# Turning the rounded GELU rows with a transposing DMA instead of TensorE

### What does this kernel compute?

```python
def act_quant(x):
    scale = 127.0 / jnp.clip(jnp.max(jnp.abs(x), axis=-1, keepdims=True), 1e-05)
    q = jnp.clip(jnp.round(x * scale), -128.0, 127.0) / scale
    return x + jax.lax.stop_gradient(q - x)

def bitlinear(x, w, b):
    xq = act_quant(rmsnorm(x))
    wq = weight_quant(w)              # -1, 0 or 1, times one scale
    return jnp.einsum('bsd,fd->bsf', xq, wq) + b

h = bitlinear(x, w1, b1)              # 1024 -> 4096
h = jax.nn.gelu(h, approximate=False)
return bitlinear(h, w2, b2)           # 4096 -> 1024
# around it: x = x + layernorm(attention(layernorm(x))), then x = x + layernorm(ffn(x))
```

### Which lines change?

The 32 transposes on TensorE and the four ACT evictions from PSUM go. Instead ACT takes the 1536 off in place, in four passes of 1024 columns over `gq`, reading float16 and writing bfloat16 to the same bytes, after GELU chunks 0 to 3. Then SP issues one DMA that transposes the whole 128x4096 tile (1 MB) from `gq` into `gT`. The DMA waits for the four passes (`gC`) and for the product that last read that `gT` buffer (`fR`). TensorE waits for the DMA (`gL`) before its first `pF` matmul, and DVE waits for it before it writes the next `gq`. `uq` stays on TensorE. In SP's program the load of `xb` moves behind the transposing DMA and the store.

```diff
@@ sync_prog
+            def turn_g(q):
+                sp.wait_ge(SM["gC"], 4 * q + 4)
+                if q >= 2:
+                    sp.wait_ge(SM["fR"], q - 1)
+                sp.dma_start_transpose(out=gT[q % 2][:], in_=gq[:].bitcast(BF16)).then_inc(SM["gL"], 16)
+
             for it in range(-1, nt + 3):
-                if it + 2 < nt and it >= 0:
-                    load_xb(it + 2)
+                a, q = it - 3, it - 1
                 if it + 3 < nt and it >= 0:
                     load_o(it + 3)
-                a = it - 3
+                if 0 <= q < nt:
+                    turn_g(q)
                 if 0 <= a < nt:
                     sp.wait_ge(SM["oR"], a + 1)
                     sp.dma_start(out=rows(dout, a), in_=fb[a % 2][:]).then_inc(SM["oSt%d" % (a % 2)], 16)
+                if it + 2 < nt and it >= 0:
+                    load_xb(it + 2)
@@ tensor_prog
-            def turn_g(q, part):
-                t.wait_ge(SM["gR"], q + 1)
-                t.wait_ge(SM["gXE"], fill[0])
-                for k in range(8):
-                    k0 = 1024 * part + 128 * k
-                    ins = t.transpose(pG[:, k, :], gq[:, k0:k0 + 128], idh[:])
-                ins.then_inc(SM["gX"], 1)
-                fill[0] += 1
...
                     if 0 <= c < nt:
                         if ch == 0:
-                            t.wait_ge(SM["gXE"], fills_to(it))
+                            t.wait_ge(SM["gL"], 16 * c + 16)
...
-                    if 0 <= q < nt and 3 <= ch < 7:
-                        turn_g(q, ch - 3)
@@ scalar_prog
-            def evac_g(q, part):
-                s.wait_ge(SM["gX"], fill[0] + 1)
-                if q >= 2:
-                    s.wait_ge(SM["fR"], q - 1)
-                s.activation(gT[q % 2][:, 8 * part:8 * part + 8, :], pG[:], ACT.Identity,
-                             bias=mmag[:, 0:1]).then_inc(SM["gXE"], 1)
-                fill[0] += 1
+            def centre_g(q, part):
+                if part == 0:
+                    s.wait_ge(SM["gR"], q + 1)
+                piece = gq[:, 1024 * part:1024 * part + 1024]
+                s.activation(piece.bitcast(BF16), piece, ACT.Identity, bias=mmag[:, 0:1]).then_inc(SM["gC"], 1)
...
-                    if 0 <= q < nt and 3 <= c < 7:
-                        evac_g(q, c - 3)
+                    if 0 <= q < nt and c < 4:
+                        centre_g(q, c)
@@ vector_prog, g_quant(b)
                 if b >= 1:
-                    v.wait_ge(SM["gX"], fills_to(b + 1) - (1 if b + 1 < nt else 0))
+                    v.wait_ge(SM["gL"], 16 * b)
```

More of the change, by code:

```diff
@@ L159, in build_program @@
         names += ["vR%d" % i for i in range(4)]
-        names += ["mvR", "rsR", "tNm", "tX", "tE", "gX", "gXE", "pjR", "qkE", "vE", "sR", "dS", "eP", "nD", "tD", "avR",
+        names += ["mvR", "rsR", "tNm", "tX", "tE", "pjR", "qkE", "vE", "sR", "dS", "eP", "nD", "tD", "avR",
                   "oE", "oF", "aA", "totR", "meanR", "mS", "wrR", "w8R", "onesR"]
@@ L163, in build_program @@
         names += ["xbL0", "xbL1", "oSt0", "oSt1"]
-        names += ["yR", "hR", "fR", "yE", "hE", "fE", "gE", "zE", "dY", "dZ", "dF", "aZ", "sQ", "uR", "gR",
+        names += ["yR", "hR", "fR", "yE", "hE", "fE", "gE", "zE", "dY", "dZ", "dF", "aZ", "sQ", "uR", "gR", "uX", "uE", "gC", "gL",
                   "oR", "pRy", "pRz", "pRg", "pRf", "vO", "gO", "sO"]
@@ L168, in build_program @@
             SM[name] = ctx.enter_context(nc.semaphore(name))
-        def fills_to(it):
-            return 4 * min(max(it - 1, 0), nt) + min(max(it + 1, 0), nt)
         def w_src(q):
@@ L430, in tensor_prog @@
             t.wait_ge(SM["woL"], 16)
-            fill = [0]
             def turn_u(y):
                 t.wait_ge(SM["uR"], y + 1)
-                if fill[0]:
-                    t.wait_ge(SM["gXE"], fill[0])
+                if y >= 1:
+                    t.wait_ge(SM["uE"], y)
                 for k in range(8):
                     ins = t.transpose(pG[:, k, :], uq[:, 128 * k:128 * k + 128], idh[:])
-                ins.then_inc(SM["gX"], 1)
-                fill[0] += 1
-            def turn_g(q, part):
-                t.wait_ge(SM["gR"], q + 1)
-                t.wait_ge(SM["gXE"], fill[0])
-                for k in range(8):
-                    k0 = 1024 * part + 128 * k
-                    ins = t.transpose(pG[:, k, :], gq[:, k0:k0 + 128], idh[:])
-                ins.then_inc(SM["gX"], 1)
-                fill[0] += 1
+                ins.then_inc(SM["uX"], 1)
             for it in range(-1, nt + 3):
-                y, b, c, q = it + 1, it, it - 2, it - 1
+                y, b, c = it + 1, it, it - 2
                 if y < nt:
@@ L466, in tensor_prog @@
                         if ch == 0:
-                            t.wait_ge(SM["gXE"], fills_to(it))
+                            t.wait_ge(SM["uE"], b + 1)
                             if b == 0:
@@ L595, in scalar_prog @@
             s.wait_ge(SM["oF"], 16 * nst)
-            fill = [0]
             def evac_u(y):
-                s.wait_ge(SM["gX"], fill[0] + 1)
+                s.wait_ge(SM["uX"], y + 1)
                 if y >= 2:
                     s.wait_ge(SM["hR"], 8 * (y - 1))
-                s.activation(uT[y % 2][:], pG[:], ACT.Identity, bias=mmag[:, 0:1]).then_inc(SM["gXE"], 1)
-                fill[0] += 1
-            def evac_g(q, part):
-                s.wait_ge(SM["gX"], fill[0] + 1)
-                if q >= 2:
-                    s.wait_ge(SM["fR"], q - 1)
-                s.activation(gT[q % 2][:, 8 * part:8 * part + 8, :], pG[:], ACT.Identity,
-                             bias=mmag[:, 0:1]).then_inc(SM["gXE"], 1)
-                fill[0] += 1
+                s.activation(uT[y % 2][:], pG[:], ACT.Identity, bias=mmag[:, 0:1]).then_inc(SM["uE"], 1)
+            def centre_g(q, part):
[3 more added lines that the diff above has]
+                s.activation(piece.bitcast(BF16), piece, ACT.Identity, bias=mmag[:, 0:1]).then_inc(SM["gC"], 1)
             for it in range(-1, nt + 3):
@@ L811, in u_quant @@
                 if y >= 1:
-                    v.wait_ge(SM["gX"], fills_to(y - 1))
+                    v.wait_ge(SM["uX"], y)
                 v.tensor_scalar(uq[:], zb[y % 5][:], cca[:, 0:1], ccb[:, 0:1],
```

### What did one profiled run look like?

How to read it: one execution, slowest core, us unless ns; L and a number is a source line. 1 busy time by engine, 2 the same in 40 slices (tenths; PEclk the granted TensorE clock), 3 DMA queues, 4 the chain that set the end, 5 groups by cost and what they waited for, 6 DMA issues and landing times.

```text
span 3143.1 us, 58614 instructions; the slowest of 8 cores (3129.8 to 3143.1 us)
## 1 busy us (share of the span) xinstructions
PE 2946.3 (94%) x20482; PEld 1434.5 (46%) x20482; DVE 2379.2 (76%) x4042; ACT 1633.8 (52%) x1922; POOL 415.2 (13%) x1096
## 2 busy tenths in 40 slices
PE   4899999999716999999999999999999999999997
PEld 2444444444303444444444444444444444444443
DVE  2688888888626777877877877877777777778774
ACT  2788799999603344444444444444444444444442
POOL 3111111111001111111111111111111111111110
PEclk9999999999858999999999999999999999999999
DMA  9888777776661111111111111111111111111100
GB/s 150 207 231 230 197 199 201 195 201 178 171 172 38 30 48 35 37 48 35 40 46 34 42 43 34 43 42 34 44 42 34 45 41 34 46 40 34 45 17 28
DMA packets 283810, 268.16 MB, mean 85 GB/s; under 512 B 216064, under 2 KB 230400, under 8 KB 281088
## 3 DMA queue, kind: packets, MB, share of 16 engines
q1 hardware_dynamic: 230704, 140.08, 16.2%
q10 hardware_dynamic: 27936, 83.90, 9.1%
q0 software_dynamic: 24880, 40.42, 6.3%
HBM read 197.21 MB, written 75.50 MB: 87 GB/s over the span
## 4 chain that ended last, share of the span: by engine, by line
PE 85%; DVE 7%; DMA 4%; issue 2%; ACT 1%; POOL 0%; SPq 0%; DVEq 0%; ACTq 0%; POOLq 0%
PE pF L487 25%; PE pH L474 24%; PE pj L360 14%; PE pY L459 7%; PE pj L371 7%; PE pG L447 4%; DMA xs<-x 2%; DMA vh<-vscr 1%; PE pO L399 1%; PE pS L387 1%; PE pG L438 1%; DVE gq L843 1%; PE pX L339 1%; DVE hb L821 1%; DVE yb L764 1%
## 5 line engine op out<-in xcount | busy, mean ns | idle before, releaser
L474 PE MATMUL pH<-w,uT 128*128 128x512 fp8e4 x4096 | 967.6, 379 | 5.7 <-DVE hb L821 4.2
L487 PE MATMUL pF<-w,gT 128*128 128x512 fp8e4 x4096 | 966.0, 379 | 3.6 <-DVE fb L752 3.6
L624 ACT ACTIVATE hb<-hb 128x512 f32<-128x512 f32 x512 | 321.6, 628 | 1094.0 <-DVE hb L821 1094.0
L487 PEld LDWEIGHTS pF<-w,gT 128*128 128x128 bf16 x4096 | 400.4, 98 | 486.4 <-issue 4.5
L474 PEld LDWEIGHTS pH<-w,uT 128*128 128x128 bf16 x4096 | 390.2, 98 | 430.6 <-issue 7.9
L821 DVE SCALAR_TENSOR_TENSOR hb<-pH,two,b1b 128x512 f32<-128x512 f32 x512 | 380.5, 744 | 263.6 <-PE pH L474 256.7
L360 PE MATMUL pj<-tT,wq 128*128 128x512 bf16 x2048 | 481.1, 384 | 10.6 <-DVE vn L670 7.8
L826 DVE TENSOR_REDUCE gm<-hb 128x1 f32<-128x512 f32 x512 | 346.5, 677 | 16.9 <-ACT hb L624 16.9
L609 ACT ACTIVATE gT<-pG,mmag 128x1024 bf16<-128x1024 f16 x256 | 282.3, 1103 | 56.8 <-PE pG L447 56.8
L360 PEld LDWEIGHTS pj<-tT,wq 128*128 128x128 bf16 x2048 | 189.7, 99 | 223.9 <-issue 21.5
L459 PE MATMUL pY<-wo,ol 128*128 128x512 bf16 x1024 | 237.5, 386 | 22.4 <-DMA ol<-oscr 22.4
(11 more groups left out here) (97 smaller groups left out, 2866.9 us busy)
## 6 DMA issues: line engine op xcount, KB each, us to landing
wst<-w1T ACTq DMA_DIRECT2D x64, 512.0 KB, 7.3
wst<-w2T ACTq DMA_DIRECT2D x64, 512.0 KB, 6.6
xb<-x SPq DMA_DIRECT2D x64, 512.0 KB
out<-fb SPq DMA_DIRECT2D x64, 512.0 KB
xs<-x POOLq DMA_DIRECT2D x120, 256.0 KB, 7.7
vscr<-vn SPq DMA_DIRECT2D x128, 128.0 KB, 7.1
vh<-vscr SPq DMA_DIRECT2D x128, 128.0 KB, 7.4
oscr<-oT SPq DMA_DIRECT2D x16, 1024.0 KB
```

The lines of the kernel that those rows point to most:

```text
L474: ins = t.matmul(pH[:, n % 3, :], uT[b % 2][:, et, :], w1[:, et, 512 * ch:512 * ch + 512], start=(et == 0), stop=(et == 7))
L487: ins = t.matmul(pF[:, 512 * half:512 * half + 512], gT[c % 2][:, kt, :], w2[:, kt, 512 * half:512 * half + 512], start=(kt == 0), stop=(k ...
L624: s.activation(hb[:, 512 * c:512 * c + 512], hb[:, 512 * c:512 * c + 512], ACT.Gelu).then_inc(SM["gE"], 1)
```

### How fast was the old version?

| | before |
|---|---|
| median of 3 runs | 3141.63 us |
| profiled execution (core 5, the slowest): span | 3143.1 us |
| PE busy | 2946.3 us (94%) |
| DVE busy | 2379.2 us (76%) |
| ACT busy | 1633.8 us (52%) |
| PE `pH` L474, share of the chain that ended last | 24% |
| PE `pF` L487, the same | 25% |
| PE `pG` L447 (turning `gq`), the same | 4% |
| PE `pG` L447: busy, count | 156.4 us, 2048 |
| ACT `gT` L609 (evicting it): count, mean of one | 256, 1103 ns |
| DVE `gq` L843: count, mean of one | 64, 2353 ns |
| granted PE clock, 1500 to 2900 us | 1.00 |

### What happened to the run time?

The kernel now needs 3.9% less time.

The kernel after takes 3017.41 us (median of 4 runs, 3015.93 to 3019.42) against 3141.81 us for the kernel before in the same comparison. The ratio is 0.9605, 95% interval 0.9591 to 0.962: 124 us or 4% faster.

A forecast was written before the change was run, and what follows sets the result against it. TensorE (PE) was taken to bound the second stage, busy nearly all of each 33.3 us iteration. 3141.6 us less 115 for the transposes plus 7 for the open DMA at the end gave 3033 us, range 3012 to 3320.

The forecast's parts named there:

- The price of a group of eight transposes: Second stage, TensorE: a group costs 0.45 us start to start; four groups in 64 iterations give 115 us.
- The saving in the iterations: Second stage: without the transposes an iteration takes 31.5 us instead of 33.3, 115 us in all.
- VectorE and ScalarE: Second stage: VectorE loses 1.8 of 4.1 us waiting, staying just behind TensorE; ScalarE does the same four 1.1 us passes, earlier.
- The DMA's duration: From ScalarE's last pass to the next pF: 6 to 12 us for 1 MB, hidden up to 15.5 us.
- The end and the start of the kernel: At the kernel's end one DMA lies open, some 7 us more; no term for the start.
- The strongest way to the other side: Second stage: slow transposing DMA, D past 17.3 us; D = 20 gives 36 us an iteration, 3314 us; slower had chance 0.36.
- that ring: Second stage: pF, pH chunk 3, pass, DMA, next pF takes 16 us + D, D being the DMA's duration.

### Why was the prediction right?

The forecast was 3033 us, faster; the measured time is 3017.4 us, 15.6 us less. The main cause is the one it named: TensorE bounded the second stage, and the 32 transposes of each iteration left its program. With 32 blank transposes in each iteration put back on TensorE, and the DMA still turning the data, the kernel takes 3126.6 to 3130.5 us. So about 111 of the 124 us are TensorE's own time.

- **The price of a group of eight transposes.** The prediction took 0.45 us from the start-to-start distance in the timeline, and not the 0.61 us a group (2.4 an iteration) that the busy time suggests. That was right: putting the blank groups back costs 0.445 us each. The Trainium skill, page "TensorE: Matmul & The Clock Gate", section "Wait — 56ns, not 53.3ns?", gives 55.6 ns from start to start for 128 columns at full clock. Eight of them are 0.445 us, an estimate from that page, and this trace agrees.
- **The term that was mis-sized.** The saving in the iterations was put at 115 us and measured 125.7 us (33.49 to 31.46 us an iteration over 62). The prediction had nothing for short waits of TensorE until ScalarE had emptied the single `pG`. They make the 0.25 us by which an iteration of the kernel before is still longer than one with the blank transposes put back (33.49 against 33.24 us). The trace of the kernel before shows 16.3 us of them as late starts of the transposes, and nearly none as idle time, because the drawn ends of the matmuls cover them. With blank transposes that wait for nobody the kernel stays 13 us under the kernel before, and these late starts fall to 1.5 us.
- **VectorE and ScalarE.** They were expected to keep up, and did. VectorE's wait for the product `pH` fell from 4.1 to 2.1 us an iteration, and a pass of ScalarE in place takes 1133 ns against 1103 for the eviction.
- **The DMA's duration.** The estimate was 6 to 12 us from the issue, with up to 15.5 us hidden. It lands after 6.7 us, and 15.2 us lie between ScalarE's last pass and the `pF` that needs it. With a second such DMA behind the first in each iteration the operand came 14.7 us after the pass, and once the load of `xb` was put ahead of them this kernel took 3031.9 us, 14.5 us more, of which about 7 us were at the end of the kernel and 0.1 us in each iteration. So the single DMA was hidden with about 8 us to spare. The Trainium skill, page "Advanced Engine Details and Errata", section "X-Bar Transpose (TRN2)", expects 350 to 400 GB/s of a transposing DMA. For 1.05 MB that would be 2.6 to 3.0 us, an estimate from that page. Here the landing takes 6.7 us, and the measurement decides.
- **The end and the start of the kernel.** 7 us more were expected at the end for the one DMA that lies open, and it was 3.1 us. On the slowest core TensorE waited 3.99 us for that DMA, and its last 64 matmuls took 2.6 us more at a lower clock. Two cores with the same wait and no lower clock ended 44.8 us behind the start of their last `gq`, only 0.6 us later than before. The start was not counted at all: the time from the first `gq` to the second fell from 31.4 to 28.2 us. There the kernel before had waits for ScalarE to empty `pG` of 2.36 and 2.74 us, and with the blank transposes put back that time was 27.2 to 28.2 us.
- **The strongest way to the other side.** The prediction had the DMA, of D us from issue to landing, close a ring: `pF`, `pH` chunk 3, ScalarE's pass, the DMA, the next `pF`, in 16 us + D. This step is wrong, though the forecast didn't need it. In the kernel after VectorE evicts chunk 3 some 3 us later than `pH` has it ready, so a late `pF` doesn't delay the pass at once. With three transposing DMAs one behind the other in each iteration, and the load of `xb` ahead of them, that ring gave 38.9 us an iteration and 3506 us. Measured were 35.95 us and 3317.3 us. The ring through the single `gq` buffer fits: 13.5 us from the start of `gq` to the end of the last pass, plus 22.5 us of DMA, makes 36.0 us. It isn't shown by itself, as VectorE waited for the DMAs ahead of `gq` in 22 of 28 iterations and no run had a second `gq` buffer.
- **What the prediction had not looked at.** In the order of SP's program that the change uses, something binds still earlier: the load of `xb` behind the transposing DMA. With a second DMA in that order the kernel took 3242.0 us, slower than the kernel before, and VectorE waited 136.3 us for `xb` in 1000 us. With the load ahead of both DMAs it took 3031.9 us, and VectorE waited for no DMA between 1500 and 2500 us. With one DMA the load is in time, so the forecast came out without this step: that was luck.

### What carries over to other kernels?

Where an engine is busy all the time and others wait for it, as TensorE here, work taken off it is worth its start-to-start distance, plus the waits around its hand-offs. Read both from the starts in a timeline: here the busy time put a group at 0.61 us where it cost 0.445, and the idle time showed a few us of waits where the starts showed 16.3. Before moving data movement to a DMA, compare its duration with the time until the data is read, and look at what stands behind it in the same queue: here the operand had 8 us to spare, but the load behind it only some 3.8 us (an estimate), less than the 7.8 us that one more DMA adds.

### What did the runs show of the hardware?

A transposing DMA of 1 MB from SBUF to SBUF put (494896 - 230704)/64 = 4128 packets and 1.05 MB on the queue, that is 254 bytes a packet on average. It held SP's queue for 4.83 us, where a plain load of 512 KB held it for 0.58 us. It took 5.7 us of all 16 engines (28.9% of 3015.1 us less 16.2% of 3143.1 us, over 64) and landed after 6.7 us. Its median was 6.7 us in every run, with one, two or three of them in an iteration (the longest 8.5 us). Made one behind the other, the second brought the operand 7.8 us later and the third another 7.5 us.

A wait of TensorE could cost more than its length. This is the timeline of the kernel with three DMAs and `xb` ahead, and then its windows (us, busy time and instructions of each engine, granted clock, DMA share, GB/s):

```profile
2027.59 3.55 PE L484 MATMUL pF<-w,gT 128*128 128x512 fp8e4 x8 [4.36 <-DMA gT<-gq]
...
2032.70 1.89 PE L484 MATMUL pF<-w,gT 128*128 128x512 fp8e4 x8
```

```profile
2018.00:2023.00 5.00, 5.00 (x25) 2.16 (x22) 4.16 (x6) 4.71 (x3) 0.00 (x0) 1.00 0.36 70
...
2027.60:2031.10 3.50, 3.50 (x9) 1.23 (x10) 3.40 (x4) 0.36 (x1) 0.00 (x0) 0.52 0.50 107
2031.20:2036.00 4.80, 4.80 (x24) 2.21 (x23) 4.45 (x7) 2.88 (x4) 0.00 (x0) 1.00 0.25 88
```

After 4.36 us of idleness the granted clock was 0.52, near the lower level of 1.2 GHz, and eight matmuls took 3.55 us instead of 1.89. Then it was 1.00 again, the level of 2.4 GHz. In the kernel after, `pF` meets such a wait only once, ahead of the last tile:

```profile
2963.62 13.97 PE L481 MATMUL pF<-w,gT 128*128 128x512 fp8e4 x64 [1.98 <-DVE fb L739]
2981.58 16.53 PE L481 MATMUL pF<-w,gT 128*128 128x512 fp8e4 x64 [3.99 <-DMA gT<-gq]
```

The length of the wait alone doesn't decide it. In this same execution five of the eight cores took 16.4 to 16.5 us for these 64 matmuls after a wait of 4.0 us, at a granted clock of 0.50 in the first 3.8 us on the core shown. Cores 1 and 6, after the same wait, took 13.97 us at 1.00.
